# Attention over a graph: both halves of the weighted sum in one block a batch, with two copies of the transposed probabilities

## What was changed

`probs_t` gets a second copy, chosen by the batch's parity. `weighted` does both halves, and is called once a batch, in slot 2 of the next step; the call in slot 5 is gone. The semaphore `pv_mm` counts one a batch instead of two, and the waits on it are adapted: copies into `probs_t` now wait for the weighted sum of two batches before.

```diff
-        probs_t = sb("probs_t", [P, H, C, N])
+        probs_t = sb("probs_t", [P, 2, H, C, N])
...
 def move_probs(b, h):                      # VectorE; the same on ScalarE
-                wait(dve, pv_mm, b.count(G, h // HG + 1 - G))
-                nc.vector.tensor_copy(probs_t[:, h, :, :], pt_ps[h % 2][:, :, :]).then_inc(pt_out[h % 2], 1)
+                wait(dve, pv_mm, b.count(1, -1))
+                nc.vector.tensor_copy(probs_t[:, b.slot(2), h, :, :], pt_ps[h % 2][:, :, :]).then_inc(pt_out[h % 2], 1)
...
 def normalise(b):
-                wait(dve, pv_mm, b.count(G, G))
+                wait(dve, pv_mm, b.count(1, 1))
...
-            def weighted(b, g):
+            def weighted(b):
 
                 wait(pe, v_ready, b.count(1, 1))
                 for half in range(2):
-                    wait(pe, pt_out[half], b.count(HG, 2 * (g + 1)))
-                if g == 0:
-                    wait(pe, attn_f, b.count(1, 0))
-                for c in range(C):
-                    for j in range(HG):
-                        h = HG * g + j
-                        last = nc.tensor.matmul(o_ps[HD * j:HD * (j + 1), g, :],
-                                                v_sb[:, b.slot(4), c, HD * h:HD * (h + 1)],
-                                                probs_t[:, h, c, :], start=(c == 0), stop=(c == C - 1))
+                    wait(pe, pt_out[half], b.count(HG, HG))
+                wait(pe, attn_f, b.count(1, 0))
+                for g in range(G):
+                    for c in range(C):
+                        for j in range(HG):
+                            h = HG * g + j
+                            last = nc.tensor.matmul(o_ps[HD * j:HD * (j + 1), g, :],
+                                                    v_sb[:, b.slot(4), c, HD * h:HD * (h + 1)],
+                                                    probs_t[:, b.slot(2), h, c, :], start=(c == 0),
+                                                    stop=(c == C - 1))
                 last.then_inc(pv_mm, 1)
...
                         transpose_sums(b.plus(-1))
-                        weighted(b.plus(-1), 1)
+                        weighted(b.plus(-1))
...
                         project_qk(b.plus(2), 1, wk_s)
-                    if h == 5 and has(n, 0):
-                        weighted(b, 0)
```

More of the change, by code:

```diff
@@ L704, in move_probs @@
                 wait(act, pt_mm, b.count(H, h + 1))
-                wait(act, pv_mm, b.count(G, h // HG + 1 - G))
-                nc.scalar.activation(probs_t[:, h, :, :], pt_ps[h % 2][:, :, :], ACT.Copy).then_inc(
+                wait(act, pv_mm, b.count(1, -1))
+                nc.scalar.activation(probs_t[:, b.slot(2), h, :, :], pt_ps[h % 2][:, :, :], ACT.Copy).then_inc(
                     pt_out[h % 2], 1)
```

## The program it belongs to

```
# x: (32, 256, 256) float32, adj: (256, 256) float32, 8 heads of 32
h = relu(layernorm(x))
x = x + (adj @ h) @ W0 + b0                            # graph layer
h = relu(layernorm(x))
q, k, v = h @ Wq + bq, h @ Wk + bk, h @ Wv + bv        # split into 8 heads
s = q @ k^T / sqrt(32) + (1 - adj) * -1e9
out = x + (softmax(s) @ v) @ Wo + bo                   # attention layer
```

## The kernel as it stood

| | us |
|---|---|
| median of 3 runs | 606.15 (604.88 to 607.98) |
| span of the profiled execution | 605.0 |
| TensorE busy (matmul) | 567.2, 94% |
| VectorE busy | 521.4, 86% |
| ScalarE busy | 494.1, 82% |
| GpSimd busy | 430.4, 71% |
| weighted sum, matmuls of line 877 | 70.1 in 1024 records, mean 392 ns |
| TensorE idle for exponentials (line 853 behind line 696) | 13.2 in 11 waits, longest 2.1 |
| share of TensorE in the chain that ended last | 88% |

### Its profile

How to read it: one execution, slowest core, us unless ns; L and a number is a source line. 1 busy time by engine, 2 the same in 40 slices (tenths; PEclk the granted TensorE clock), 3 DMA queues, 4 the chain that set the end, 5 groups by cost and what they waited for, 6 DMA issues and landing times.

```text
span 605.0 us, 18238 instructions
## 1 busy us (share of the span) xinstructions
PE 567.2 (94%) x5128; PEld 512.3 (85%) x5128; DVE 521.4 (86%) x1752; ACT 494.1 (82%) x1545; POOL 430.4 (71%) x544
## 2 busy tenths in 40 slices
PE   3789999999989998999989999899999999999985
PEld 2678899999979997999989999799988999998863
DVE  5798999999789997799979999799977999988884
ACT  4368898888888987788978888788877898888882
POOL 4856878877867877677877777688776787875311
PEclk9889999999999999999999999999998999999998
DMA  7066665565566555377654557755555665555660
GB/s 208 2 140 157 159 156 135 145 162 147 148 160 164 141 148 146 98 174 174 150 139 118 146 145 172 174 118 147 144 146 141 158 148 145 136 142 132 151 161 36
DMA packets 52940, 86.38 MB, mean 143 GB/s; under 512 B 10256, under 2 KB 11792, under 8 KB 52880
## 3 DMA queue, kind: packets, MB, share of 16 engines
q1 hardware_dynamic: 52736, 85.50, 57.7%
q10 hardware_dynamic: 144, 0.26, 0.1%
HBM read 10.23 MB, written 8.39 MB: 31 GB/s over the span
## 4 chain that ended last, share of the span: by engine, by line
PE 88%; DVE 4%; ACT 3%; issue 3%; DMA 1%; POOL 0%; DVEq 0%; ACTq 0%; POOLq 0%
PE d_ps L787 44%; PE pt_ps L853 18%; PE s_ps L841 11%; PE o_ps L877 11%; PE d_ps L862 2%; ACT probs L696 2%; PE d_ps L813 2%; DVE s_ps L524 1%; DMA xt<-in_x_dram 1%; DVE qk_s L475 0%; DVE h1t_s L461 0%; DVE nmax L524 0%; ACT h L653 0%; DVE x L513 0%; ACT qk_f L683 0%
## 5 line engine op out<-in xcount | busy, mean ns | idle before, releaser
L696 ACT ACTIVATE probs<-s_ps,nmax 128x256 f32<-128x256 f32 x512 | 239.3, 478 | 64.5 <-DVE nmax L524 63.9
L524 DVE CUSTOM_DVE_ANT_0 s_ps<-s_ps,far 128x256 f32<-128x256 f32 x512 | 206.4, 447 | 45.9 <-PE s_ps L841 34.4
L853 PE MATMUL pt_ps<-ident,probs 128*128 128x128 f32 x1024 | 155.1, 274 | 15.2 <-ACT probs L696 13.2
L853 PEld LDWEIGHTS pt_ps<-ident,probs 128*128 128x128 f32 x1024 | 117.7, 140 | 19.8 <-issue 11.6
L841 PE MATMUL s_ps<-qk_st 128*128 128x256 f32 x512 | 113.4, 303 | 0.4 <-ACT probs L696 0.4
L696 ACT ACTIVATION_READ_ACCUMULATOR probs<-s_ps,nmax 128x1 f32 x512 | 106.2, 207 | 0.0
L841 PEld LDWEIGHTS s_ps<-qk_st 128*128 128x128 f32 x512 | 78.7, 191 | 26.0 <-issue 15.7
L307 POOL TENSOR_TENSOR qk_s<-qk_f,qk_s 128x512 fp32r<-128x512 f32 x60 | 77.0, 1284 | 27.0 <-DVE qk_s L469 27.0
L533 DVE COPY probs_t<-pt_ps 128x512 f32<-128x512 f32 x128 | 85.6, 668 | 3.6 <-PE pt_ps L853 3.6
L706 ACT ACTIVATE probs_t<-pt_ps 128x512 f32<-128x512 f32 x128 | 78.6, 614 | 4.9 <-PE pt_ps L853 1.5
L307 POOL TENSOR_TENSOR attn_s<-attn,attn_s 128x512 fp32r<-128x512 f32 x31 | 40.1, 1292 | 45.1 <-DVE attn_s L455 45.1
(11 more groups left out here) (76 smaller groups left out, 1056.9 us busy)
## 6 DMA issues: line engine op xcount, KB each, us to landing
qk_st<-qk_s SPq DMA_DIRECT2D x512, 128.0 KB, 2.4
xt<-in_x_dram SPq DMA_DIRECT2D x32, 256.0 KB, 3.1
out_dram<-x SPq DMA_DIRECT2D x32, 256.0 KB, 2.3
adj_nat<-in_adj_dram ACTq DMA_DIRECT2D x1, 256.0 KB, 3.8
w_in<-in_L_gnn_weight_dram SPq DMA_DIRECT2D x1, 256.0 KB, 3.8
w_in<-in_L_gnn_Wq_dram SPq DMA_DIRECT2D x1, 256.0 KB, 6.0
w_in<-in_L_gnn_Wk_dram SPq DMA_DIRECT2D x1, 256.0 KB, 6.7
w_in<-in_L_gnn_Wv_dram SPq DMA_DIRECT2D x1, 256.0 KB, 6.6
```

Of the source, the lines that this page charges most:

```text
L524: last = nc.vector.tensor_tensor_reduce(bank[:, c, :], bank[:, c, :], far[:, c, :], 1.0, BIG, ALU.add, ALU.min, nmax[:, b.slot(2), h, c:c ...
L696: last = nc.scalar.activation(probs[:, h % 4, c, :], s_ps[h % S_BANKS][:, c, :], ACT.Exp, bias=nmax[:, b.slot(2), h, c:c + 1], scale=-1.0, ...
L853: last = nc.tensor.transpose(pt_ps[h % 2][:, d, P * c:P * (c + 1)], probs[:, h % 4, c, P * d:P * (d + 1)], ident[:, :])
```

## Forecast, written ahead of the run

It took TensorE as the loop's bound: 0.33 us a batch over 32 batches is 10.6 us, less about 0.8 (last batch), 0.6 (draining steps) and 1 us (product of v), net about 8. It predicted 598.0 us, between 594 and 603.

## Measured

The kernel now needs 2.4% more time.

The change makes the kernel slower: 621.9 us (617.7 to 623.9) against 607.07 (604.88 to 608.23), ratio 1.0235 (1.0191 to 1.0279).

A forecast was written before the change was run, and what follows sets the result against it.

The forecast's parts named there:

- Joining saves 0.33 us a batch: Weighted halves on TensorE: one of two changeovers and some start time go, 0.2 to 0.5 us a batch, 0.33 taken.
- Whatever TensorE no longer does comes straight off: In the loop, 312 to 364 us: TensorE is the bound, so its saved time is gained unless another engine ends last.
- The residual that the product of v waits for comes just in time: Product of v, starting some 1.2 us earlier: at 321.04, residual ends at 320.96; 1 us in all allowed for it.
- VectorE cannot follow, 609 us: Strongest rival: VectorE, 91% busy, turns the gain into waits; residual 0.1 us late each batch gives 609 us; slower overall 0.04.
- The second copy only loosens waits: Second copy of the probabilities: it only loosens waits; no time of its own was put on it.
- 0.8 for the uncovered first half of the last batch: Last batch: the first half moves to where nothing covers it, a cost of about 0.8 us.

## Looking back

### Why the prediction was wrong

It forecast 598.0 us, a gain of 8; the kernel lost 14.8 (607.07 to 621.9 us). A step of the pipeline, one batch, has slots 0 to 7; what follows counts from the scores of slot 5 to the aggregation in slot 1 of the next step. An ordinary batch is one away from the turn of the loop.

**Joining saves 0.33 us a batch: right.** Two halves held 1.00 us each with 0.10 in and 0.10 out for the second pair of changeovers; the joined block holds 1.87 and saves one pair. 2.20 minus 1.87 is 0.33. The forecast was anywhere from 0.2 to 0.5, so the exact match is luck. With both halves moved to slots 2 and 3 but kept apart, the kernel took 628.31 us and a batch 18.24, 0.37 more than joined. The Trainium skill, "TensorEngine Tiling (Array Packing)", Key Properties, says that a change of the tiling mode drains TensorE; the 0.10 in and 0.10 out of this trace fit that.

**"Whatever TensorE no longer does comes straight off": this step failed.** It read a stretch in which TensorE was busy 52.00 of 52.00 us as one where only TensorE counts. The condition it added, unless another engine then ends last, was already near: the batch has two parts. From the scores of slot 5 to the aggregation of slot 1, VectorE works through its list almost without idle time, from the row extreme of those scores to the residual whose bank the aggregation overwrites, and ScalarE's norm for the transposes of h1 hangs on the same run. The residual ended 8.74 us after the scores start before the change and 8.71 after it, the norm 7.39 and 7.38: the run did not get shorter when TensorE had less to do. With it TensorE needs at least 8.94 us there. It had 9.19 us of work, so it arrived just after the others and no wait showed: the slack was 0.25 us. From slot 1's aggregation to slot 5's scores TensorE is the bound.

**The main cause of the loss is the place.** The change took 1.20 us of work (the first half and its changeovers) out of the covered part, which shortened by the slack alone, 9.19 to 8.94, and put 0.87 into the part where TensorE is the bound, which went from 8.04 (17.23 less 9.19) to 8.93 (17.87 less 8.94). Sum: 0.89 less 0.25 is 0.64 us an ordinary batch. Runs that show it: about 0.77 us of filler matmuls put back into slot 5 of the changed kernel left the batch at 17.91 us (625.78 in all, 3.9 us more for some 23 us of work); 0.86 us of them in slot 2 made it 18.74 (643.85 in all). With a VectorE copy within the run shortened by 0.22 us the changed kernel gained 0.20 us a batch and took 614.8 us; with one just behind the run shortened by 0.23 it gained nothing (622.31). The run is not VectorE's alone: its copies of the high parts of q and k end 0.27 to 0.30 us after an instruction of GpSimd in the traces (0.05 where the copy of q was cut to 64 columns), so part of what VectorE shows as work there is waiting for GpSimd.

**The residual that the product of v waits for comes just in time: right, and too narrow.** That product has no new wait (it starts at 345.26, the residual ends at 345.17). I looked at the first hand-over behind the removed block and took its slack for that of the stretch; the hand-overs that failed are two and three slots further on, the transposes of h1 and the aggregation, behind all that VectorE still had to do in between.

**VectorE cannot follow, 609 us: near the mechanism, priced too low and with slower given a chance of 0.04.** It was named with 0.1 us a batch beyond the gain; by starts TensorE waits 0.95 us a batch (8.94 less 7.99 us of work), some 0.6 beyond the 0.33 saved. That VectorE was busy for 91% of the stretch hid where it rests: in the changed kernel in slots 3 to 5, and hardly at all from slot 5 to slot 2.

**The second copy only loosens waits: right.** With the second copy and its waits, and the halves left in their old slots, the kernel took 607.91 us, ratio 1.0003 (0.9978 to 1.0028).

**The sum over the execution.** Of 17.0 us between the two profiled executions, 0.9 lie ahead of the transposes of h1 that start at 59.87 us before and 60.73 after; of the 28 batches from there on, 23 ordinary ones give 13.9, the five with the turn of the loop give back 4.1 (19.35 to 20.91 us before, 19.07 to 19.38 after), and the end, from the last transposes of h1, gives 6.3 (48.5 to 54.9). The end is not settled: with the second copy alone, TensorE's order being the old one, it took 51.2, so at least 2.7 of the 6.3 is not the moved half; in the six traces of kernels with the moved half it took 51.0 to 54.9. In the execution after, the granted clock was 0.72 from 605 to 617 us (part of it at 1.2 instead of 2.4 GHz, with an idle time of 2.3 us near its beginning); before, it was 0.81 in the last 10 us. The prediction's 0.8 for the uncovered first half of the last batch wasn't tried by itself.

### What to carry to other kernels

An engine that is busy all the time may still owe its period to another one's in-order run: measure, from the release that starts the run to the hand-over that ends it, how long the run takes and how much work the busy engine has meanwhile. Here the two differed by 0.25 us, and that was all that could be gained by taking work out of there; take work from the stretches where the engine really is alone, and leave or move work into the covered one. Follow such a run through the engines that it passes, as a record can show a wait for another engine as work. When a piece of work is moved, price its old place and its new place apart, as a filler put into each shows it at once.

### What the runs showed of the hardware

- A second half that follows the first on the same tiles costs 0.87 us instead of 1.00 and its changeovers of 0.10 in and 0.10 out; with the first half done twice in the block, the third half cost 0.86 as well.
- Cutting a VectorE copy from 512 to 64 columns took it only from 1.19 to 0.96 us, while GpSimd ran an addition over 512 columns next to it; where no GpSimd work ran beside it, at the turn of the loop in the kernel before, the full copy took 0.42 us. GpSimd in the stretch of the changed kernel where the full copy starts at 352.68 and ends at 353.87:

```profile
352.28 1.30 POOL L336 TENSOR_TENSOR x1c<-x,c_bc 128x512 f32<-128x512 f32 x1
```

  The copy ends 0.29 us after GpSimd's addition does (353.58), and the one cut to 64 columns 0.04 us after (353.74 and 353.70), so its length is mostly a wait that it shows as work. The Trainium skill, "SBUF — State Buffer", Who interferes with whom, says that a VectorE copy in a two-port mode and a GpSimd instruction exclude one another and that the later one waits for the whole of the earlier; the two ends agree with it. The copies of q's and k's high parts in the run show the same: they end 0.28 and 0.27 us after GpSimd's subtractions beside them (344.29 and 349.69), and the one of k takes 1.00 us, where a like copy of h, with no long GpSimd instruction beside it, takes 0.44.
